# Weight quantisation moved between the steps of an attention pipeline

**Trace summary.** The page is one execution under the profiler, slowest core; times in us unless marked ns, Lnnn a source line. Parts: engine busy times, 40 slices in busy tenths (PEclk is TensorE's granted clock), DMA queues, the critical chain, the costliest instruction groups (busy, mean ns, idle before and its releaser), DMA issues. The chain is left out here.

```text
span 772.4 us, 22781 instructions
## 1 busy us (share of the span) xinstructions
PE 703.7 (91%) x8759; PEld 481.7 (62%) x8800; DVE 616.1 (80%) x1425; ACT 532.6 (69%) x886; POOL 443.7 (57%) x456
## 2 busy tenths in 40 slices
PE   1899999998999999999649999999999999999996
PEld 0789888887888888888524444444444444444442
DVE  2587888898988888898557888888888888888886
ACT  2455566676666776766477777777778777778775
POOL 6277877777797777778734444444444444444442
PEclk9999999999999999999659999999999999999999
DMA  6122222332223231201000000000000000000001
GB/s 180 62 83 81 98 83 84 99 98 78 67 80 95 74 106 62 70 22 52 2 1 0 28 15 28 28 28 16 28 29 14 29 28 28 15 28 28 15 28 42
DMA packets 20989, 39.28 MB, mean 51 GB/s; under 512 B 2321, under 2 KB 2449, under 8 KB 20881
## 3 DMA queue, kind: packets, MB, share of 16 engines
q1 hardware_dynamic: 20880, 37.82, 15.0%
HBM read 29.43 MB, written 8.39 MB: 49 GB/s over the span
## 5 line engine op out<-in xcount | busy, mean ns | idle before, releaser
L961 POOL TENSOR_TENSOR fz<-inter,finv 128x512 fp8e4<-128x512 f32 x128 | 151.1, 1181 | 216.1 <-DVE finv L1010 216.1
L943 ACT ACTIVATE fzb<-fz 128x512 bf16<-128x512 fp8e4 x128 | 144.1, 1126 | 0.0
L975 DVE TENSOR_TENSOR inter<-sg,u_ps 128x512 f32<-128x512 f32 x128 | 88.0, 687 | 57.3 <-ACT sg L930 50.2
L899 PE MATMUL g_ps<-gateT,hT 128*128 128x512 bf16 x497 | 130.9, 383 | 2.3 <-PEq L165 1.3
L917 PE MATMUL y_ps<-downT,iT 128*128 128x512 bf16 x499 | 130.7, 381 | 0.7
L899 PE MATMUL u_ps<-upT,hT 128*128 128x512 bf16 x499 | 130.5, 381 | 0.7
L950 ACT ACTIVATE iT<-t_ps 128x512 bf16<-128x512 bf16 x128 | 76.4, 597 | 78.7 <-PE t_ps L907 78.7
L428 PE MATMUL o_ps<-vals,pT 128*128 128x33 f32 x1024 | 126.3, 279 | 2.1 <-issue 1.9
L428 PEld LDWEIGHTS o_ps<-vals,pT 128*128 128x128 f32 x1024 | 122.2, 196 | 7.0 <-issue 3.1
L689 DVE TENSOR_REDUCE tops<-s_ps 128x8 f32<-128x1024 f32 x64 | 75.3, 1218 | 25.8 <-PE s_ps L381 25.7
L647 POOL TENSOR_TENSOR wy<-wM,wy 128x512 f32<-128x512 bf16 x48 | 54.5, 1163 | 67.8 <-DVE wM L810 67.8
(11 more groups left out here) (89 smaller groups left out, 1185.3 us busy)
## 6 DMA issues: line engine op xcount, KB each, us to landing
x<-x_dram SPq DMA_DIRECT2D x32, 256.0 KB, 2.7
ctx<-ctx_dram SPq DMA_DIRECT2D x32, 256.0 KB, 3.0
out_dram<-y SPq DMA_DIRECT2D x32, 256.0 KB, 2.0
wraw<-w_gate_dram SPq DMA_DIRECT2D x16, 256.0 KB, 3.6
wraw<-w_up_dram SPq DMA_DIRECT2D x16, 256.0 KB, 3.9
wraw<-w_down_dram SPq DMA_DIRECT2D x16, 256.0 KB, 4.5
ident<-identity_dram SPq DMA_DIRECT2D x1, 64.0 KB, 2.0
```

Source lines behind the costliest of these rows:

```text
L899: mm = nc.tensor.matmul(to[:, s, :], hT[:, tile, k * P:(k + 1) * P], w[:, k, cols], start=(k == 0), stop=(k == NK - 1))
L943: nc.scalar.activation(blocks_last(zb[:, s, :]), z8[:, c % 3, :].rearrange("p (b j) -> p j b", b=NB), ACT.Copy).then_inc(zb_ready, 1)
L961: nc.gpsimd.tensor_tensor(z8[:, c % 3, :].rearrange("p (b j) -> p b j", b=NB), inter[:, s, :].rearrange("p (b j) -> p b j", b=NB), inv[:, ...
L975: nc.vector.tensor_tensor(inter[:, s, :], sg[:, s, :], u_ps[:, s, :], ALU.mult).then_inc(inter_ready, 1)
```

**Timings so far.**

| | before |
|---|---|
| median of 3 runs | 774.39 us (772.65 to 778.58) |
| profiled execution, its time and its span | 774.21 us, 772.4 us |
| PE busy | 703.7 us, 91% |
| PE weight loads busy | 481.7 us, 62% |
| DVE busy | 616.1 us, 80% |
| ACT busy | 532.6 us, 69% |
| POOL busy | 443.7 us, 57% |
| stretch 60 to 200 us (140 us): PE, DVE, ACT, POOL busy | 131.41, 119.30, 89.39, 109.03 us |
| granted TensorE clock in that stretch | 0.96 |

**Computes.**

```python
def _quantize_elem(x, ebits, mfrac, max_norm):
    ax = jnp.abs(x)
    priv = jnp.floor(jnp.log2(jnp.where(ax == 0, 1.0, ax)))
    min_exp = float(-2 ** (ebits - 1) + 2)
    priv = jnp.maximum(priv, min_exp)
    scale = jnp.exp2(priv - mfrac)
    q = jnp.round(x / scale) * scale
    return jnp.clip(q, -max_norm, max_norm)

def _quantize_mx(x, ebits, mfrac, emax_elem, max_norm):
    xb = x.reshape(shp[:-1] + (shp[-1] // BLOCK, BLOCK))      # BLOCK = 32
    amax = jnp.max(jnp.abs(xb), axis=-1, keepdims=True)
    sexp = jnp.floor(jnp.log2(jnp.where(amax == 0, 1.0, amax))) - emax_elem
    scale = jnp.exp2(sexp)
    q = _quantize_elem(xb / scale, ebits, mfrac, max_norm) * scale
...
# _q_act(x) = _quantize_mx(x, 2, 3.0, 2.0, 7.5); _q_w(w) = _quantize_mx(w, 2, 1.0, 2.0, 6.0)

def reference(x, ctx_2048, L0_ffn_w_gate, L0_ffn_w_up, L0_ffn_w_down):
    # x, ctx: (32, 128, 512); w_gate, w_up: (2048, 512); w_down: (512, 2048)
    x = x + mha(layernorm(x), ctx_2048, ctx_2048)             # 16 heads of 32, causal
    h = layernorm(x)
    gate = einsum('bsh,oh->bso', _q_act(h), _q_w(w_gate))
    up = einsum('bsh,oh->bso', _q_act(h), _q_w(w_up))
    return x + einsum('bsh,oh->bso', _q_act(silu(gate) * up), _q_w(w_down))
```

**Change tried.** Clamp and scaling of the weights move to odd steps, and their turns follow. Powers and magic stand further ahead in VectorE's list, the powers are taken as 16-bit halves, and the magic has two buffers, one of them in a part of `hT` that is not yet used. The hidden tile is turned one step later, between the turn of the maxima and their subtraction, and has three buffers. On ScalarE the values are copied first in the step.

```diff
--- before.py
+++ after.py
@@ -33,6 +33,7 @@
 BF16 = mybir.dt.bfloat16
 FP8 = mybir.dt.float8e4
 I32 = mybir.dt.int32
+U16 = mybir.dt.uint16
 ALU = mybir.AluOpType
 ACT = mybir.ActivationFunctionType
 AX = mybir.AxisListType.X
@@ -81,7 +82,7 @@
 ROUND_H = 13
 WIDEN_H = 14
 SCALE_H = 15
-TURN_H = 16
+TURN_H = 17
 AHEAD = 3
 LOAD_CTX = 3
 COPY_VALS = 6
@@ -92,10 +93,10 @@
 W_POWERS = 7
 W_ROUND = 7
 W_BACK2 = 8
-W_CLAMP = 8
-W_TURN0 = 8
-W_TURN1 = 9
-W_TURN2 = 9
+W_CLAMP = 9
+W_TURN0 = 10
+W_TURN1 = 10
+W_TURN2 = 11
 HALVES = 3
 SPARE = 6
 CONSTS = 20
@@ -202,17 +203,18 @@
         fac = sb("fac", [P, 4, NB], BF16)
         z8 = sb("z8", [P, 2, D], FP8)
         zb = sb("zb", [P, 2, D], BF16)
-        hq = sb("hq", [P, 2, D], BF16)
+        hq = sb("hq", [P, 3, D], BF16)
         wraw = sb("wraw", [P, KINDS, D], F32)
         wamax = sb("wamax", [P, KINDS * NB], F32)
         wpow = sb("wpow", [P, KINDS, NB + 1], I32)
         winv = sb("winv", [P, KINDS * NB], I32)
         wfac = sb("wfac", [P, 2, KINDS * NB], BF16)
         wy = sb("wy", [P, KINDS, D], F32)
-        wM = sb("wM", [P, KINDS, D], BF16)
+        wM_even = sb("wM", [P, KINDS, D], BF16)
+
+        wM = (wM_even, hT[:, TILES - 2 * KINDS:TILES - KINDS, :])
         wq = wM
-
-        wpowers = hT[:, TILES - SPARE:, :].rearrange("p t c -> p (t c)").bitcast(F32)
+        wpowers = hT[:, TILES - KINDS:, :].rearrange("p t c -> p (t c)")
 
         s_ps = ps("s_ps", [P, HG, GROUPS, P], F32)
         o_ps = ps("o_ps", [P, O_BANKS, D], F32)
@@ -286,7 +288,7 @@
 
         def turns_until(step):
 
-            return sum(2 * p + lag <= step for p in range(TILES // 2) for _, lag in TURN_ORDER)
+            return sum(2 * p + lag + (kind == 1) <= step for p in range(TILES // 2) for kind, lag in TURN_ORDER)
 
         def hiddens_until(step):
 
@@ -437,10 +439,10 @@
                 step = n + dict(TURN_ORDER)[kind]
                 pe.wait_ge(wq_ready, i + 1)
                 wait(pe, tw_free, turns_before(i, kind))
-                wait(pe, th_free, hiddens_until(step - 1))
+                wait(pe, th_free, hiddens_until(step if kind == 1 else step - 1))
                 for k in range(NK):
                     mm = nc.tensor.transpose(turnw[:, k * P:(k + 1) * P],
-                                             wq[:, kind, k * P:(k + 1) * P], identb[:, :])
+                                             wq[i % 2][:, kind, k * P:(k + 1) * P], identb[:, :])
                 mm.then_inc(tw_ready, 1)
 
             def turn_hidden(n):
@@ -449,13 +451,13 @@
                 wait(pe, tw_free, turns_until(n + TURN_H))
                 for k in range(NK):
                     mm = nc.tensor.transpose(turnh[:, k * P:(k + 1) * P],
-                                             hq[:, n % 2, k * P:(k + 1) * P], identb[:, :])
+                                             hq[:, n % 3, k * P:(k + 1) * P], identb[:, :])
                 mm.then_inc(th_ready, 1)
 
-            steps([(SCORE, scores), at(W_TURN1, turn_weights, 1), (TURN_Q, turn_q), at(WEIGH, weigh, 0),
-                   at(W_TURN2, turn_weights, 2), (TURN_K, turn_k), (SCORE, turned_scores),
-                   (SCORE, turn_maxima), (SCORE, mask_turned), (SCORE, subtract_maxima),
-                   at(WEIGH, weigh, 1), at(W_TURN0, turn_weights, 0), (TURN_H, turn_hidden)])
+            steps([(SCORE, scores), at(W_TURN2, turn_weights, 2), (TURN_Q, turn_q), at(WEIGH, weigh, 0),
+                   at(W_TURN0, turn_weights, 0), (TURN_K, turn_k), (SCORE, turned_scores),
+                   (SCORE, mask_turned), (SCORE, turn_maxima), (TURN_H, turn_hidden),
+                   (SCORE, subtract_maxima), at(WEIGH, weigh, 1), at(W_TURN1, turn_weights, 1)])
 
         @block.scalar
         def _(act):
@@ -530,6 +532,7 @@
                     act.wait_ge(st_done, TILES)
                 if n >= TILES - SPARE:
                     act.wait_ge(wM_steps, TILES // 2 * 2)
+                    act.wait_ge(tw_ready, TILES // 2 * KINDS)
                 nc.scalar.activation(hT[:, n, :], turnh, ACT.Copy).then_inc(th_free, 1)
 
             def copy_weights(n, kind):
@@ -544,10 +547,10 @@
                 nc.scalar.activation(to, turnw.rearrange("p (k c) -> p k c", k=NK),
                                      ACT.Copy).then_inc(tw_free, 1)
 
-            steps([(HIDDEN, hidden), at(W_TURN1, copy_weights, 1), (TURN_Q, copy_q),
-                   (NORMALISE, normalise), at(W_TURN2, copy_weights, 2), (TURN_K, copy_k),
-                   (WIDEN_H, widen), (COPY_VALS, copy_values), (SCORE, copy_maxima), (SCORE, exponentials),
-                   at(W_TURN0, copy_weights, 0), (TURN_H, copy_hidden)])
+            steps([(COPY_VALS, copy_values), (HIDDEN, hidden), at(W_TURN2, copy_weights, 2),
+                   (TURN_Q, copy_q), (NORMALISE, normalise), at(W_TURN0, copy_weights, 0),
+                   (TURN_K, copy_k), (WIDEN_H, widen), (SCORE, copy_maxima), (TURN_H, copy_hidden),
+                   (SCORE, exponentials), at(W_TURN1, copy_weights, 1)])
 
         @block.gpsimd
         def _(pool):
@@ -644,7 +647,7 @@
                     return
                 i = n // 2
                 pool.wait_ge(wM_steps, i * 2 + 2)
-                nc.gpsimd.tensor_tensor(wy[:, kind, :], wM[:, kind, :], wy[:, kind, :],
+                nc.gpsimd.tensor_tensor(wy[:, kind, :], wM[i % 2][:, kind, :], wy[:, kind, :],
                                         ALU.subtract).then_inc(wr_steps, 1)
 
             def round_weights_back(n, kind):
@@ -652,7 +655,7 @@
                     return
                 i = n // 2
                 pool.wait_ge(wr_steps, i * KINDS + kind + 1)
-                nc.gpsimd.tensor_tensor(wq[:, kind, :], wM[:, kind, :], wy[:, kind, :],
+                nc.gpsimd.tensor_tensor(wq[i % 2][:, kind, :], wM[i % 2][:, kind, :], wy[:, kind, :],
                                         ALU.subtract).then_inc(wback_steps, 1)
 
             steps([(OUT, add_attention), at(W_BACK2, round_weights_back, 2), (ROUND_H, round_hidden),
@@ -759,8 +762,8 @@
 
             def scale_hidden(n):
                 dve.wait_ge(zb_clamped, n + 1)
-                wait(dve, th_ready, n - 1)
-                nc.vector.tensor_tensor(blocks_last(hq[:, n % 2, :]), blocks_last(zb[:, n % 2, :]),
+                wait(dve, th_ready, n - 2)
+                nc.vector.tensor_tensor(blocks_last(hq[:, n % 3, :]), blocks_last(zb[:, n % 2, :]),
                                         fac[:, n % 4, :].unsqueeze(1).to_broadcast([P, BLOCK, NB]),
                                         ALU.mult).then_inc(hq_ready, 1)
 
@@ -797,17 +800,18 @@
                 i = n // 2
                 dve.wait_ge(wy_ready, (i + 1) * KINDS)
                 wait(dve, wM_steps, i * 2)
-                nc.vector.tensor_scalar(wpowers.bitcast(I32),
-                                        wy[:, :, :].rearrange("p k d -> p (k d)").bitcast(I32),
-                                        EXP_FIELD, None, ALU.bitwise_and).then_inc(wM_steps, 1)
+                halves = wy[:, :, :].rearrange("p k d -> p (k d)").bitcast(U16)
+                nc.vector.tensor_scalar(wpowers.bitcast(U16),
+                                        halves.rearrange("p (d t) -> p d t", t=2)[:, :, 1],
+                                        EXP_FIELD >> 16, None, ALU.bitwise_and).then_inc(wM_steps, 1)
 
             def weight_magic(n):
                 if n % 2:
                     return
                 i = n // 2
                 dve.wait_ge(wM_steps, i * 2 + 1)
-                wait(dve, tw_ready, i * KINDS)
-                nc.vector.tensor_scalar(wM[:, :, :].rearrange("p k d -> p (k d)"), wpowers, W_MIN_POW,
+                wait(dve, tw_ready, (i - 1) * KINDS)
+                nc.vector.tensor_scalar(wM[i % 2][:, :, :].rearrange("p k d -> p (k d)"), wpowers, W_MIN_POW,
                                         W_MAGIC, ALU.max, ALU.mult).then_inc(wM_steps, 1)
 
             def clamp_weights(n):
@@ -815,7 +819,7 @@
                     return
                 i = n // 2
                 dve.wait_ge(wback_steps, (i + 1) * KINDS)
-                nc.vector.tensor_scalar(wq[:, :, :], wq[:, :, :], W_MAX, -W_MAX,
+                nc.vector.tensor_scalar(wq[i % 2][:, :, :], wq[i % 2][:, :, :], W_MAX, -W_MAX,
                                         ALU.min, ALU.max).then_inc(wq_clamped, 1)
 
             def scale_weights(n):
@@ -823,18 +827,18 @@
                     return
                 i = n // 2
                 dve.wait_ge(wq_clamped, i + 1)
-                w = wq[:, :, :].rearrange("p k (j b) -> p k j b", b=NB)
+                w = wq[i % 2][:, :, :].rearrange("p k (j b) -> p k j b", b=NB)
                 f = wfac[:, i % 2, :].rearrange("p (k b) -> p k b", b=NB)
                 nc.vector.tensor_tensor(w, w, f.unsqueeze(2).to_broadcast([P, KINDS, BLOCK, NB]), ALU.mult
                                         ).then_inc(wq_ready, 1)
 
-            steps([(OUT, reciprocals), (OUT, weigh_outputs), 
```

(13 more changed lines are left out.)

**Effect.** The kernel now needs 3.2% more time.

The changed kernel took 800.32 us (median of 4 runs, 798.88 to 801.65) against 774.48 us before (median of 4 runs, 772.65 to 778.58); the ratio is 1.0325, with a 95% interval of 1.0278 to 1.0372. The forecast was 752 us, 738 to 768. The profiled execution spans 798.7 us, 26.3 us more than before.

What follows compares the result with a forecast made beforehand. In the attention stage, about 385 of 774 us, TensorE and VectorE were taken as both nearly full. About 24 us of removed TensorE waits, less about 2 us for draining, gave 22 us saved: 752 us, range 738 to 768.

Steps and rivals of the forecast that it cites:

- TensorE has some 1.5 us of other work after the scores, which absorbs VectorE's lateness: Attention stage: about 1.5 us of TensorE work after the scores, beyond what the maxima take, should absorb VectorE's lateness.
- TensorE's waits, 18.5 us in 280, are nearly all given back, 22 us in the whole kernel: Attention stage: removed waits for maxima, weights and shared bank, 1.5 us a pair, about 24 us, less 2 for draining.
- powers and magic move ahead inside the step and the work stays about the same: VectorE's 9.8 us attention step: powers and magic come earlier, work about unchanged, perhaps half a us less with 16-bit powers.
- The other side as it was told: VectorE binds the loaded attention step, GpSimd slows it; pair grows 0.8 us, about 786 us; slower by over 1%: 0.08.
- one more draining step costs 2 us: Attention stage: one more draining step takes about 2 us off the roughly 24 us gained.
- The feed-forward stage: The FFN stage, outside the attention stage where the change acts, was forecast not to change.

Runs made afterwards that it cites:

- the kernel whose longest wait was 0.4 us: Changed kernel with GpSimd's two rounding steps of the weights done on 16 of 512 columns: 752.68 us, granted clock 1.00.

**Why the prediction was wrong.**

The main cause of the loss is an odd step of VectorE (each second step) that became too long, to which two parts of the change contribute and which neither makes alone. With the clamp and scaling put back in even steps the kernel took 770.8 us, with powers and magic put back last 774.0 us, with both back 772.5 us, and with both moved 800.3 us; the kernel before took 774.5 us. The moved clamp and scaling bring 2.4 us into the odd step (224.74 to 227.18 in the trace), of which 1.0 us is stretch of the clamp, 1.52 us for 0.55. The early magic lets GpSimd round from 219.88 to 225.85, where before it waited for the magic until 213.00, behind these stages. While it rounds, VectorE's stages of the hidden tile stretch: powers and inverses from 0.17 to 1.13 us each and the clamp of the hidden tile from 0.28 to 0.60 us, 2.2 us in all. The magic itself gives 0.4 us back. VectorE's work from the maxima to the next reciprocals grew from 7.3 to 11.5 us, by 4.2 us. It had 1.5 us of idle time in that step, and the step grew from 9.8 to 12.4 us. The other step of the pair, which lost that work, gave only 0.8 us back (12.2 to 11.4 us). With GpSimd's rounding cut to 16 of 512 columns and VectorE's list untouched, the kernel took 752.7 us with all steps at 9.8 to 10.7 us. GpSimd has less to do there too, but it shows that VectorE's list fits when nothing stretches it.

- **That TensorE has some 1.5 us of other work after the scores, which absorbs VectorE's lateness.** This is the step that failed. VectorE's work in the step grew by 4.2 us, against 1.5 us of slack. Even by the prediction's own terms clamp and scaling bring 2.9 us into the step, 2.4 with the half us saved on the powers, and what exceeds 1.5 us got no term. The stretch by GpSimd, 2.2 us on the hidden tile's stages, was left out too. And the step looked only at the score maxima, which TensorE needs late in the step. It left out that VectorE's lateness first delays the reciprocals and the reading of the weighed values, and TensorE's next weighing waits for these, early in the step, because they free its PSUM banks. So a part of the work that was to fill the time, the weighing, stood still itself. The wait had been nearly absent (1.0 us in 280 us) and became 22.7 us, up to 3.0 us each.
- **That TensorE's waits, 18.5 us in 280, are nearly all given back, 22 us in the whole kernel.** This was wrong too, and by itself turns a forecast of faster into about the same. With both harmful moves undone and all the wait fixes kept, the kernel took 772.5 us against 776.6. The waits for the scaled weights and the shared bank went to nothing, but 10.7 us of waiting in front of the weighing took their place, each of these waits ending 0.1 us behind VectorE's reading of the values; all waits together, from 60 to 340 us, fell only from 19.6 to 15.4 us. The reading that fits is that VectorE had been pacing TensorE, and that each wait was only the place where TensorE noticed; no run shows this separately for the kernel before.
- **That powers and magic move ahead inside the step and the work stays about the same.** Their own time did not grow (0.96 us for 0.95, and 0.56 for 0.96 us). What they release did not stay where it was. With an added wait that only holds GpSimd's rounding until the hidden factors are written, and VectorE's list untouched, the kernel took 781.3 us; held longer, 785.0 us. So 19 and 15 of the 26 us hang on when the rounding runs.
- **The other side as it was told**, that VectorE binds the loaded step with GpSimd slowing powers, magic and clamp, had the right shape. It was priced at 0.8 us a pair of steps (16 of them make 787 us, not the 786 stated); 20.2 us over 31 tile steps are 1.3 us a pair. The clamp was slowed as it said, powers and magic hardly. It missed the two instructions on 128x16 elements, which need 0.17 us alone and took up to 1.13 us.
- **The clock was no term of the sum.** After the longest stall TensorE was granted 0.51 for 7 us, and the weighing took 3.27 us for 1.87 us. Over 100 to 340 us the clock was 0.92 instead of 0.96. With two levels, full and half, that is some 38 us at the lower level instead of 19. An estimate from this is at most 10 us of the loss in that stretch, since half of the added 19 us is the most that the halved rate can cost. How much of the loss comes from the waits and how much from the clock was not separated.
- **That one more draining step costs 2 us.** The drain, from the last score maxima to the first feed-forward product, grew by 8.1 us. In the kernels with either part undone it grew by 2.5 us (clamp in even steps) and 3.7 us (powers last) over the 38.2 us of before; the remaining 4 to 6 us appear only with both parts together and were not taken apart.
- **The feed-forward stage** did not change, as forecast: 369.4 for 371.4 us from its first product to the end.

On the stretch, the Trainium skill says the same in its own terms: "SBUF — State Buffer", section "SBUF: two separate sides", describes the port pair that VectorE's faster modes share with GpSimd as "an exclusive lock, not a bandwidth split", held for a whole instruction. The trace agrees: the 128x16 powers of the changed kernel end at 223.37, at the end of a GpSimd instruction (223.34), and take 1.13 us beside instructions of about 1.15 us. On the clock, the Trainium skill's page "TensorE: Matmul & The Clock Gate", Part 1, says that a monitor halves TensorE's rate when it has lately been idle; the trace agrees, with 0.51 behind the 4 us in which TensorE was busy for 1.02.

**What to carry to other kernels.**

When two engines hand tiles back and forth, count what the busier one must finish in each step before every release, also the release of a buffer, and not only the result that the change is about. A stage moved ahead starts its consumer sooner: look in the timeline for what will then run beside that consumer, above all for small `tensor_scalar` instructions of VectorE when the consumer is GpSimd. Many short waits on an engine that is 90% busy may be one limit seen in many places, and removing them then moves them; here, with both harmful moves undone, that was worth 3.6 us and not 22.

**What the runs showed of the hardware.**

- VectorE's `tensor_scalar` on 128x16 elements (the hidden tile's powers) took 0.15 to 0.18 us in all 32 instances before, and up to 1.13 us beside GpSimd's 128x512 instructions; the 128x1536 bf16 clamp took 0.55 us undisturbed and 1.52 us disturbed. Both were stretched by the same 0.96 to 0.97 us, although one needs three times as long as the other.
- A `tensor_tensor` of VectorE is touched too, less regularly: scaling on 128x1536 took 0.96 us where GpSimd was idle, and 1.68 and 1.80 us where its normalising or rounding of the weights ran.
- The weights' powers taken as 16-bit halves, every second one, cost as much as 32-bit ones, 0.96 for 0.95 us, while the magic read from bf16 instead of f32 took 0.56 for 0.96 us.
- TensorE's granted clock fell behind nine of ten stalls of 2.1 to 3.0 us in the changed kernel (60 to 340 us), and not at all (1.00 from 100 to 340 us) in the kernel whose longest wait was 0.4 us.
